# The end of an image network with other matmul shapes, and a recurrent scan with another order of work on VectorE

### Which function is being tuned?

```python
x = jnp.transpose(x, (0, 2, 3, 1))              # 16 images, 64 x 64 pixels, 32 channels
x = _gelu(x @ fc1_w + fc1_b)                    # 32 -> 64
h = (x @ fc2_w + fc2_b)[..., 0]                 # 64 -> 1
...
def _mlp(params, z):
    W0, W1, P0, P1 = params
    h = jax.nn.silu(z @ W0 + z @ P0)
    return h @ W1 + h @ P1
loss_fn = lambda params, kk, vv: jnp.mean((_mlp(params, kk) - vv) ** 2)
def step(carry, xs):                            # once per token; 32 sequences, 96 tokens
    cp, cm = carry
    k_t, v_t, q_t, a_t, th_t, e_t = xs
    g = jax.vmap(jax.grad(loss_fn))(cp, k_t, v_t)
    nm = cm * e_t - th_t * g
    np_ = cp * (1.0 - a_t) + nm
    return (np_, nm), jax.vmap(_mlp)(np_, q_t)
```

### What was edited?

Image end: fc1 is held once per half of the partitions, so each hidden matmul contracts 64 rows, with v = 0 in partitions 0 to 63 and v = 1 in 64 to 127. fc2 becomes the stationary operand (32 columns with the two wanted ones shifted by turn), the activations stream through as 512 moving columns, and all 32 turns of a half accumulate in one bank, each of four (group parity, v) pairs in its own 32 partitions. One bias add, four transposes and eight copies per half bring the sums to the output layout. Odd turns use two more PSUM banks for the hidden layer. The last layer's Gelu writes the activations in another order.

Scan: APART goes from 4 to 3. VectorE's instructions of a step are reordered so that steps of different dependence chains alternate. The product of the prediction and the target's term are two slots of y_prod that the sum takes in; ScalarE writes the target's term and copies y into its history, in place of VectorE. The product for the backward pass takes dy_now, in two halves of the partitions.

```diff
-    fc1 = np.zeros((C, 4, 2, 2, 64), np.float32)
+    fc1 = np.zeros((4, C, 2, 64), np.float32)
...
-                                    MM(acc[:, v, :], fc1[:, v, :], chan[:, p % 2, :], start=True, stop=True).then_inc(acc_full, 1)
...
-                for m in range(4):
-                    col = v * 32 + p * 4 + m
-                    mm = MM(ring[:, (start + 4) % RING, col:col + 17:16], gl[:, v, m * 128:(m + 1) * 128], fc2[:, :], start=True, stop=True)
+                    def turn(i):
+                        if i >= 3:
+                            pe.wait_ge(drained, at + RING + i - 2)
+                        for m in range(4):
+                            mm = T(ring[:, turn_bank(half, i), m * 128:(m + 1) * 128], pixel_channel(i // PH)[:, :, i % PH * 4 + m], ident[:, :])
+                        mm.then_inc(filled, 1)
+                    def first_layer(i):
+                        pe.wait_ge(drained, at + RING + i + 1)
+                        if i >= 2:
+                            pe.wait_ge(acc_read, SEEN + acc_at + 2 * (i - 1))
+                        for v in range(2):
+                            MM(hidden(half, i, v), fc1[v * 64:(v + 1) * 64, :], chan[v * 64:(v + 1) * 64, i % 2, :], start=True, stop=True, skip_group_check=True).then_inc(acc_full, 1)
+                    def second_layer(i):
+                        g, p = i // PH, i % PH
+                        row = g // 2 * PH + p
+                        for v in range(2):
+                            tile = (g % 2 * 2 + v) * 32
+                            pe.wait_ge(acc_read, SEEN + acc_at + 2 * i + v + 1)
+                            mm = MM(ring[tile:tile + 32, end_bank(half, 0), :], fc2[:, 30 - 2 * row:62 - 2 * row], gl[:, i % 2, v, :], start=row == 0, stop=True, skip_group_check=True)
+                        return mm
+                    turn(0)
+                    for i in range(TURNS):
+                        if i + 1 < TURNS:
+                            turn(i + 1)
+                        first_layer(i)
+                        if i:
+                            second_layer(i - 1)
...
-    APART = 4
+    APART = 3
...
+                                A(y_prod[:, g, :, 0], cols_at(M["v_y"], g, t), ACT.Copy, scale=-2.0 / DM)
...
+                            for g in range(2):
+                                act.wait_ge(yprod_ready, 2 * t + g + 3)
+                                for b2 in range(2):
+                                    h, o = half(b2)
+                                    ins = A(y_at(g, c, slot)[h], dy_now[h, g, 0, o], ACT.Copy)
+                                ins.then_inc(h_stored, 1)
...
-                        silu(s, 1, t, i)
-                        output(s, 0, t, k)
-                        output_end(s, 0, t, i)
+                        dve.wait_ge(scores_done, 4 * t + 1)
+                        score_parts(0, t)
+                        prediction(0, t)
+                        silu(1, t)
+                        if c >= 1:
+                            full = forward_coef(0, t, k)
+                        rest_1 = silu_rest(1, t)
+                        if c >= 1:
+                            rest = coef_rest(coef_y, 0, full)
+                        silu_lo(1, rest_1)
+                        if c >= 1:
+                            coef_lo(coef_y, 0, rest)
+                        output_end(0, t, n, output_sum(0, t, n, output_chunk(0, t, n)))
...
-                        gradient_chunk(s, 0, t)
-                        gradient_scores(s, 1, t, k, (lambda: None, lambda: add_past(s, 0, t)))
+                        gradient_chunk(0, t, n)
+                        total = gradient_sum(0, t, n, first_part(0, t, n))
+                        if c >= 1:
+                            dve.wait_ge(scores_done, 4 * t + 4)
+                            rest = coef_rest(coef_h, 1, coef(coef_h, score_y(1)[:, 0:c, :], 1, k))
+                            add_past(0, t, total)
+                            coef_lo(coef_h, 1, rest)
                         if not last:
-                            hidden(s, 0, t)
-                            silu(s, 0, t + 1, i + 1)
-                        gradient_chunk(s, 1, t)
-                        add_past(s, 1, t)
+                            hidden(0, t, before[0])
+                        gradient_chunk(1, t, n)
                         if not last:
-                            hidden(s, 1, t)
+                            silu(0, t + 1)
+                        products = first_part(1, t, n)
+                        if not last:
+                            silu_lo(0, silu_rest(0, t + 1))
+                        total = gradient_sum(1, t, n, products)
+                        if c >= 1:
+                            add_past(1, t, total)
+                        if not last:
+                            hidden(1, t, before[1])
```

More of the change, by code:

```diff
@@ L370, in _ @@
                     pe.wait_ge(acc_read, acc_at + SEEN)
[L371 to L383, removed]
-                                    MM(acc[:, v, :], fc1[:, v, :], chan[:, p % 2, :], start=True, stop=True).then_inc(acc_full, 1)
[L385 to L389, removed]
+                    pe.wait_ge(drained, at + RING)
@@ new lines, in _ @@
+                    turn(0)
[5 more added lines that the diff above has]
+                            second_layer(i - 1)
+                    second_layer(TURNS - 1).then_inc(filled, 1)
+                    pe.wait_ge(drained, at + RING + TURNS + 1)
+                    for m in range(4):
+                        mm = T(ring[:, end_bank(half, 3), m * 128:(m + 1) * 128], sums[:, m * 128:(m + 1) * 128], ident[:, :])
@@ L459, in _ @@
                     at += NL * LAYER_FILLS
-                    f = Fills(at)
-                    for g in range(NGRP):
[L462 to L470, removed]
+                    for i in range(TURNS):
+                        dve.wait_ge(filled, at + i + 1)
+                        V.tensor_copy(chan[:, i % 2, :], ring[:, turn_bank(half, i), :]).then_inc(drained, 1)
+                    dve.wait_ge(filled, at + TURNS + 1)
+                    V.tensor_scalar(sums, ring[:, end_bank(half, 0), :], fc2b[:, 0:1], None, ALU.add).then_inc(drained, 1)
+                    dve.wait_ge(filled, at + TURNS + 2)
+                    if half:
+                        dve.wait_ge(ho_stored, 32 * NGRP)
+                    for g in range(NGRP):
+                        for v in range(2):
+                            src = ring[:, end_bank(half, 3), :].rearrange("p (m b v a q k) -> p b v a k q m", m=4, b=2, v=2, a=2, k=2)[:, g % 2, v, g // 2]
+                            ins = V.tensor_copy(ho[:, g, v, :].rearrange("p (k q m) -> p k q m", k=2, m=4), src)
+                    ins.then_inc(drained, 1)
+                    dve.wait_ge(drained, at + TURNS + 2 + RING)
+                    V.sem_inc(ho_ready, 1)
             @block.scalar
@@ L1739, in _, with hidden_before @@
                 dve.wait_ge(zeroed, 6)
-                KS, KP, K1, KL = 30, 1, 10, 5
+                after = lambda n: dve.wait_ge(step, n)
                 for c in range(NCH):
-                    def hidden_before(s, g, t):
+                    def hidden_before(g, t):
                         n = t - c * NC - 1
@@ L1748, in hidden_before @@
                         dve.wait_ge(base_kept, 2 * (t - c - 1) + g + 1)
[L1749 to L1758, removed]
-                        s.mark(V.tensor_tensor(rest, full, top(full), ALU.subtract))
-                        beside[1]()
-                        dve.wait_ge(step, s.base + s.n)
-                        V.tensor_tensor(lo, rest, top(rest), ALU.subtract).then_inc(coef_ready, 1)
-                        beside[2]()
@@ L1765, in silu @@
-                    def silu(s, g, t, i):
-                        dve.wait_ge(sg_ready, 2 * t + g + 1)
-                        full, rest, lo = (h_now[:, g, w, :] for w in range(3))
-                        if t >= 1:
-                            dve.wait_ge(h_stored, 2 * t + g - 1)
-                        V.tensor_tensor(full, z[:, g, :], sg[:, g, :], ALU.mult).then_inc(h_ready, 1)
-                        dve.wait_ge(h_ready, 2 * t + g + 1)
-                        s.link(V.tensor_tensor(rest, full, top(full), ALU.subtract))
-                        V.tensor_tensor(lo, rest, top(rest), ALU.subtract).then_inc(parts_ready, 1)
@@ L1875, in hidden, with silu @@
                         dve.wait_ge(d_ready, 2 * t + g + 1)
-                        s.link(V.tensor_tensor(zsum[:, g, :], d[:, g, :], slope_w[:, g, :], ALU.mult))
+                        after(max(before, s.mark(V.tensor_tensor(zsum[:, g, :], d[:, g, :], slope_w[:, g, :], ALU.mult))))
                         V.tensor_tensor(z[:, g, :], z_before[:, g, :], zsum[:, g, :], ALU.add).then_inc(z_ready, 1)
+                    def silu(g, t):
+                        dve.wait_ge(sg_ready, 2 * t + g + 1)
+                        if t >= 1:
```

(103 more changed lines are left out.)

187 lines of the change are left out of this document (59 added, 128 removed).

### Where does the old version spend its time?

One profiled execution on the slowest core, in us unless ns is written; L12 is line 12 of the kernel. 1 busy time (PEld: TensorE's weight loads), 2 busy tenths in 40 slices (PEclk: granted clock), 3 DMA queues, 4 the chain that ended last, 5 costly groups with the idle time before them and its releaser, 6 DMA issues. The chain is left out here.

```text
span 4185.6 us, 115695 instructions
## 1 busy us (share of the span) xinstructions
PE 3474.6 (83%) x47916; PEld 2796.0 (67%) x47916; DVE 2379.3 (57%) x7575; ACT 562.9 (13%) x1346; POOL 826.1 (20%) x2260
## 2 busy tenths in 40 slices
PE   6999999999999999697655456687998878869397
PEld 4888897768988977354333345576887768758354
DVE  5554554145545551223746888888687887842423
ACT  0101011311010013111221111111001010001011
POOL 1000000000000000010001645454353443522121
PEclk9999999999999999687755555555555555556599
DMA  1110100001101000100003111111001110131111
GB/s 39 17 18 2 17 5 14 2 6 18 18 2 17 2 1 2 27 0 5 0 11 92 37 40 31 33 32 35 25 26 33 27 33 23 26 91 37 32 31 23
DMA packets 189815, 97.30 MB, mean 23 GB/s; under 512 B 139591, under 2 KB 172583, under 8 KB 188680
## 3 DMA queue, kind: packets, MB, share of 16 engines
q1 hardware_dynamic: 183574, 84.19, 8.8%
q10 hardware_dynamic: 4674, 7.38, 0.5%
q0 software_dynamic: 1280, 2.10, 0.2%
HBM read 76.10 MB, written 15.96 MB: 22 GB/s over the span
## 5 line engine op out<-in xcount | busy, mean ns | idle before, releaser
L358 PEld LDWEIGHTS im_acc<-im_cwt,im_chan 128*128 128x128 f32 x2048 | 276.3, 196 | 128.6 <-issue 121.4
L204 POOL DMA_DIRECT2D image_rows<-im_ho x16 | 9.6, 603 | 1632.8 <-DVEq L470 1632.8
L479 ACT ACTIVATE im_a<-im_acc 128x512 f32<-128x512 f32 x256 | 152.9, 597 | 1252.0 <-PE im_acc L358 1252.0
L456 DVE COPY im_chan<-im_ring 128x512 f32<-128x512 f32 x192 | 132.8, 692 | 301.9 <-PE im_ring L305 301.9
L355 PE MATMUL im_acc<-im_u,im_e 97*128 97x512 f32 x512 | 275.0, 619 | 24.8 <-DVE im_u L450 24.8
L358 PE MATMUL im_acc<-im_cwt,im_chan 128*128 128x128 f32 x2048 | 277.1, 279 | 0.0
L258 PE MATMUL im_ring<-im_d,im_a 128*128 128x128 f32 (+1 forms) x2048 | 232.8, 275 | 1.6 <-DVE im_a L406 1.6
L258 PEld LDWEIGHTS im_ring<-im_d,im_a 128*128 128x128 f32 x2048 | 230.6, 192 | 3.2 <-DVE im_a L406 3.2
L415 DVE COPY im_half_t<-im_ring 128x480 f32<-128x480 f32 x192 | 168.9, 905 | 87.9 <-PE im_ring L258 87.9
L450 DVE COPY im_u<-im_ring 80x512 f32<-80x512 f32 x256 | 156.2, 678 | 98.4 <-PE im_ring L298 98.4
L1679 PE MATMUL sc_ps<-sc_coef_y,sc_dy_t 128*128 128x16 bf16 x2880 | 103.9, 175 | 125.5 <-DVE sc_coef_y L1762 124.8
(11 more groups left out here) (395 smaller groups left out, 7227.3 us busy)
## 6 DMA issues: line engine op xcount, KB each, us to landing
sc_g_row<-mem_g_rows_dram SPq DMA_DIRECT2D x96, 256.0 KB, 3.5
im_wbd<-in_c_mix_dram SPq DMA_DIRECT2D x32, 400.0 KB, 6.2
sc_w_row<-mem_w_rows_dram SPq DMA_DIRECT2D x192, 64.0 KB, 2.5
sw_g_all<-sw_gates SPq DMA_DIRECT2D x8, 768.0 KB
mem_hist_h_dram<-sc_hist_h ACTq DMA_DIRECT2D x6, 512.0 KB, 3.0
mem_hist_dz_dram<-sc_hist_dz ACTq DMA_DIRECT2D x6, 512.0 KB, 3.7
mo_hist_dz<-mem_hist_dz_dram SPq DMA_DIRECT2D x8, 384.0 KB, 6.3
mo_hist_h<-mem_hist_h_dram SPq DMA_DIRECT2D x8, 384.0 KB, 6.5
```

What stands on the lines that cost most here:

```text
L358: mm = MM(acc[:, p % 2, m:512:4], chan[:, p % 2, m * 128:(m + 1) * 128], cwt[:, bass.ds(l, 1), :].rearrange("p a c -> p (a c)"), start=Fal ...
L479: nc.scalar.activation(a[:, g, :, :].rearrange("p c (w x) -> p (c w) x", x=32)[:, :, p * 4:p * 4 + 4], acc[:, p % 2, :].rearrange("p (c m) ...
```

### What were the times without the change?

| what | value |
|---|---|
| time, median of 3 runs | 4191.66 us (4187.01 to 4192.53) |
| the profiled execution: its time / its span | 4187.34 us / 4185.6 us |
| PE busy in the span | 3474.6 us, 83% |
| VectorE (DVE) busy | 2379.3 us, 57% |
| ScalarE (ACT) / GpSimd (POOL) busy | 562.9 us / 826.1 us |
| granted TensorE clock, mean over the execution | 0.752 |
| end of the image network, first half / second half | about 734 to 873 us / 1571 to 1713 us |
| scan, first to last update of z | 2287.9 to 3694.4 us |

### What did the forecast say?

TensorE was taken to bind the image end and scan chunk c = 3, VectorE the early chunks. Savings of 95, 45 and 65 us sum to 205, cut to 185: 4005 us, range 3930 to 4090.

### What happened to the run time?

The kernel now needs 3.8% less time.

| | before | changed |
|---|---|---|
| time, median of 3 runs | 4191.66 us | 4029.3 us (4025.38 to 4041.75) |
| the profiled execution: time / span | 4187.34 / 4185.6 us | 4041.75 / 4040.0 us |
| image network until the first layer norm starts | 1725.8 us | 1630.7 us |
| scan, first copy of z to last update of z | 1415.4 us | 1347.3 us |
| stages behind the scan | 491.2 us | 504.8 us |

The ratio is 0.9622, with a 95% interval of 0.9588 to 0.9657: 3.8% faster. In the profiled executions the image network lost 95.1 us and the scan 68.1 us. The stages between the two took 4 us longer (557.2 for 553.2) and those behind the scan 13.6 us longer, though neither is changed.

A forecast was written before the change was run, and what follows sets the result against it.

The forecast's parts named there:

- The image end binds on TensorE, and paired matmuls make a turn cost 2.7 us: Image end, about 281 us: pairs side by side make 64 turns 173 us plus some 10 us of tails, saving 95 us.
- APART = 3 saves 45 us in chunk 3 until VectorE binds near 185 us: Scan, c = 3: about 2300 fewer 8-column matmuls take 69 us off TensorE, 45 us saved until VectorE binds near 185.
- The y copies, the hidden latencies and the split product give 65 us more: Scan: 1 to 1.5 us a step saved where VectorE binds, little in the last two chunks, 65 us more.
- The first term: Scan: the y copies leave VectorE, 54.3 us of its work, all but c = 0; part of the 65 us.
- The second: Scan: alternating chains hide sigmoid latency and dependent gaps; part of the 65 us, with no size of its own.
- The last two chunks give little, since coefficients make TensorE wait: Scan, last two chunks: little saved, because coefficients make TensorE wait; no size given.
- The sum: Whole kernel: savings at the image end and in the scan sum to 205 us, cut to 185, giving 4005 us.
- the cut: Whole kernel: sum lowered from 205 to 185 us for new waits on ScalarE's copies and GpSimd's products.
- The way to end slower: Image end's paired matmuls run serially, about 30 us more; silu's place cancels the other gains: 4220 us; chance of slower 0.04.

### Why was the prediction right, and where it was short?

The main cause is the end of the image network, whose matmuls now run in pairs side by side: with the new image network alone, and the old scan, the kernel took 4092.9 us against 4188.4 us in the same runs, 95.5 us of the 162 us that the whole change gave. The rest is the scan, 68 us, and of that about 50 us are the writes of y's history that left VectorE: with them put back there alone, the scan took 1397.6 us in place of 1347.3.

*The image end binds on TensorE, and paired matmuls make a turn cost 2.7 us.* Right. A turn (32 in each half of the stage) takes 2.68 us with TensorE without a gap; the stage lost 95.1 us where 95 were forecast. That the two agree to 0.1 us is luck: single executions of unchanged stages differ by several us. With the first layer spread over all partitions again, which takes its pair apart, the turn was 3.35 us and the kernel 45 us slower. In the second layer two instructions start within 0.01 us of each other as well, where four in the same partitions start 0.43 us apart; from these starts its pair is worth an estimated 0.7 us a turn, the other half of the gain. The evidence used, 40-row matmuls at 39 ns against two-column ones at 122 ns, pointed the right way: the 40-row ones stand in disjoint partitions two by two, last 238 ns each and still follow at 39 ns. But the two rows also differ in their weights, 80 columns and 128, so the distance between 39 and 122 ns isn't overlap alone. The Trainium skill says the same of the overlap (TensorE: Matmul & The Clock Gate, Part 3: Packing small matmuls): matmuls whose tile positions in the array differ run concurrently in the same array. The traces agree, 1.13 us for the pair against 1.88 us in the same partitions, and 1.05 us for the pair in disjoint columns.

*APART = 3 saves 45 us in chunk 3 until VectorE binds near 185 us.* (A chunk is 16 of the scan's 96 steps, numbered from 0 to 5; with APART = 3 the matmuls that take several parts side by side, with sums on VectorE behind them, begin at chunk 3 in place of 4.) This step failed. The number of matmuls was right, 2304 fewer; TensorE's work in the chunk fell by 56 us, where 69 were forecast. But 185 us is near VectorE's busy time in the stretch of 230 us that was read, and its busy time is not the length at which it binds. In chunk 0 of the changed kernel it is 157.7 us busy in 183 us with 7.6 us of waits for other engines, so the rest are gaps between short dependent instructions. Nor was there as much to gain: in chunk 3 of the kernel before VectorE waited 35.0 us for TensorE in all. With APART = 3 alone these waits fell by 25 us, the sums over the parts added 16 us of work (209.6 us busy for 193.8), and chunk 3 went from 257.7 to 249.6 us, 8 us. With the rest of the change it went to 235.1 us, 22.6 us, and of those 9.4 are the history writes. The step is worth more on top of the new order, 264.8 to 235.1 us, because that order alone had made the chunk 7 us longer.

*The y copies, the hidden latencies and the split product give 65 us more.* The chunks other than 3 gained 45.5 us. The first term was right in kind: 67.2 us of writes cost 50.3 us, the largest part of the scan's 68. The second was too large. The forecast of 1 to 1.5 us a step, less four writes of 0.17 us, leaves 0.3 to 0.8 us a step for it. The kernel with the new order, the new product and APART = 3 but with the history writes on VectorE needs 1397.6 us for the scan, against 1407.2 us in the old order with APART = 3. So the alternating chains, together with ScalarE's term of the target and less what the split product costs, bring 10 us over 96 steps, or 0.1 us a step, and no run took these three apart. By chunk, outside chunk 3, it is 1.0 us longer, 6.1 shorter, 2.1 longer, 2.5 shorter and 1.0 longer: chunk 1 is the only one clearly shorter. The trace of the changed kernel shows hardly any wait for the sigmoid (1.9 us in chunk 0, 0.8 or less in the others, against 9 to 10 us a chunk before), so the latency was hidden as foreseen, but other waits grew. With silu put back ahead of the wait for the scores, the sigmoid's waits rose to 32.2 us in all and the scan took 1346.4 us, the same, so hiding this latency for the second group was worth nothing by itself. The waits that VectorE now has in chunk 1 and in chunk 2 of the changed kernel:

```profile
DVE sc_z_before L1787 <- POOL H L1593: 11.6, 8, 1.8
DVE sc_y_prod L1845 <- PE sc_ps L1706: 2.2, 5, 1.2
```

```profile
DVE sc_y_prod L1845 <- PE sc_ps L1706: 12.4, 19, 1.8
DVE sc_dy_now L1869 <- PE sc_ps L1717: 4.6, 14, 0.5
```

In chunk 1 GpSimd's products of the gradients' history come after VectorE is ready for them, 11.6 us in the last eight steps; in chunk 2 it is TensorE's scores, 12.4 us, where the old order waited 2.1 us for the same scores. The first is one of the two new waits for which the prediction cut its sum of 205 us by 20; the other, on ScalarE's copies, didn't come. Which of the other moves gives time back to which was not taken apart.

*The last two chunks give little, since coefficients make TensorE wait.* Right for chunk 5 (1.6 us). Chunk 4 gave 12.5 us; the history writes are 9.9 us of it.

*The sum.* 95 for the image end came out at 95; 110 for the scan, which the cut made about 90, came out at 68. The forecast of 4005 us was 24 us too fast, by chunk 3 and by the reordering; it came that near because the cut of 20 us, meant for new waits, covered nearly half of the 42 us by which the scan's terms were too large.

*The way to end slower.* It didn't come, and its price didn't add up: four matmuls of 1.12 us and 0.5 us of transposes are 5.0 us a turn, or 319 us without the tails, 38 us more than the 281 us before and not 30. The turn with one pair taken apart shows that it was also too dear: four instructions in the same partitions took 1.88 us, not 2.24.

What the profiled execution shows on top is no part of the change. The last stage is the same in all kernels, yet its matmuls of one line spread over 182 us before (3976.9 to 4159) and 195 us after (3818.0 to 4013). Windows of that stage with TensorE only, before and then after (stretch, length, PE busy, granted clock, DMA share, GB/s; the last line is a part of the first one above it):

```profile
4060.00:4090.00 30.00, 29.43 (x93) 1.00 0.13 27
4090.00:4120.00 30.00, 28.85 (x93) 1.00 0.15 34
```

```profile
3902.00:3932.00 30.00, 29.43 (x72) 0.77 0.12 27
3932.00:3962.00 30.00, 29.43 (x93) 1.00 0.12 27
3962.00:4014.00 52.00, 50.85 (x140) 0.87 0.06 16
3916.00:3928.00 12.00, 12.00 (x20) 0.50 0.17 31
```

The engine is as busy as before, and it issues 72 instructions in 30 us where it issued 93: from 3915.3 us on, and again from 3990.4, the lower of its two clock levels, 1.2 GHz, was granted in place of 2.4, for 13.7 us each time. The matmuls there start 0.64 us apart in place of 0.32, so the two stretches cost 13.7 us, about what the stage is longer by. Two microseconds before each fall TensorE had a pause of 0.57 us; the same pauses stand every 23 us of the stage, and behind the others the clock didn't fall. It comes and goes between executions: the kernel with the silu moved spread 182 us there, with the y writes on VectorE 191 us, with the image network alone 188 us. Why the clock falls there stays open.

### What carries over to other kernels?

Where a stage is bound by TensorE and its matmuls use half of the rows or columns, put pairs in disjoint partitions: it is priced from a row before anything is built, and here the price was right within the few us by which executions differ. Where two engines are nearly level, relieving one can't be worth more than the other's waits for it (35 us here, before the new work that the relief brings); look at the wide form's new work on the second engine, and take the engine's length from a stage that it binds, not its busy time. Taking 384 small writes off the engine that binds gave 50 us of the scan; its new order, with the split product's cost in it, gave 10.

### What did the hardware show that I had not expected?

- Columns were free in the scan's matmuls: in the kernel before, 4608 matmuls with 8 moving columns took 138.1 us, and in the changed kernel 4608 with 24, 16 and 8 columns took 138.1 us too, 30 ns each, both at a granted clock near 0.5:

```profile
L1742 PE MATMUL sc_ps<-sc_coef_h,sc_h_t 128*128 128x24 bf16 (+2 forms) x4608 | 138.1, 175 | 29.7 <-DVE sc_coef_h L1826 29.7
```

  The Trainium skill (TensorE: Matmul & The Clock Gate, Wait — 56ns, not 53.3ns?) gives a floor of about 25 ns from start to start, however few columns there are. The trace has 30 ns. Here each matmul also loads 128 columns of weights, 130.4 us for the 4608, so whether the load or the matmul sets these 30 ns isn't shown.
- A write of 64 x 8 elements costs VectorE 170 ns where it reads PSUM and 202 ns where it is a plain copy in SBUF, and 384 of them are 67 us. The Trainium skill (VectorE: DVE Perf Modes, The TRN2 errata) gives VectorE's time as a fixed number of cycles on top of the elements of a partition, 58 from SBUF and 120 from PSUM, at 0.96 GHz. The rows agree that most of it is fixed: a reduction of 128 x 256 to 128 x 32 in the same loop takes 0.41 us, with 32 times the elements in a partition. They don't agree with the sizes: an estimate by that table is 69 ns for the copy and 133 ns for the one that reads PSUM, and 202 and 170 ns were measured. The same section says that a measured copy had a fixed term of about 150 cycles, which by the same working gives 165 ns, near the second.
- Two float32 matmuls in disjoint halves of the partitions take 1.13 us where in the same partitions they take 1.88, a factor of 1.66 and not 2; both times hold the latency of the last one. Counted from start to start it is 1.06 for 1.81 us: two instructions side by side take 0.53 us, and one alone 0.43.
